# Inner recurrence: per-head key products and per-chunk state products on four 32-row tiles

**Profile.** One profiled execution on the slowest core, in us unless ns is written; L12 is line 12 of the kernel. 1 busy time (PEld: TensorE's weight loads), 2 busy tenths in 40 slices (PEclk: granted clock), 3 DMA queues, 4 the chain that ended last, 5 costly groups with the idle time before them and its releaser, 6 DMA issues. The chain is left out here.

```text
span 2339.6 us, 38349 instructions
## 1 busy us (share of the span) xinstructions
PE 2235.0 (96%) x15560; PEld 1588.2 (68%) x15560; DVE 1815.1 (78%) x2359; ACT 916.0 (39%) x1305; POOL 428.4 (18%) x404
## 2 busy tenths in 40 slices
PE   5999999999998999999999999999989999979887
PEld 4888888888884555555555555555477889868676
DVE  4899999999998887877778787878746767662676
ACT  3323333233334455455455455545424232423321
POOL 0555555554533100000000000000030000024000
PEclk9999999999998999999999999999999999989898
DMA  6656566565545433343444333443220000070100
GB/s 162 190 190 202 195 195 202 190 207 180 177 158 196 128 121 120 124 126 118 126 119 120 121 125 118 127 123 119 66 68 19 1 1 1 1 252 5 50 1 18
DMA packets 152847, 278.56 MB, mean 119 GB/s; under 512 B 16224, under 2 KB 28512, under 8 KB 152672
## 3 DMA queue, kind: packets, MB, share of 16 engines
q1 hardware_dynamic: 152672, 276.11, 37.5%
HBM read 165.69 MB, written 110.36 MB: 118 GB/s over the span
## 5 line engine op out<-in xcount | busy, mean ns | idle before, releaser
L528 DVE TENSOR_TENSOR sums<-sums,probs 128x1024 f32<-128x1024 f32 x496 | 607.2, 1225 | 174.6 <-ACT probs L561 174.3
L561 ACT ACTIVATE probs<-sc 128x1024 f32<-128x1024 f32 x512 | 488.3, 1028 | 452.0 <-PE sc L587 452.0
L327 DVE TENSOR_REDUCE maxima<-sc 128x2 f32<-128x1024 f32 x512 | 598.0, 1225 | 51.6 <-PE sc L366 51.6
L384 PE MATMUL work_k<-ctxT,wkv 64*128 64x512 f32 x2304 | 612.0, 390 | 3.8 <-ACT ctxT L334 3.8
L386 PE MATMUL work_v<-wkv,ctxT 64*128 64x512 f32 x2304 | 612.0, 390 | 0.0
L386 PEld LDWEIGHTS work_v<-wkv,ctxT 64*128 64x128 f32 x2304 | 425.8, 185 | 79.5
L599 PE MATMUL po<-probs,v 128*64 128x512 f32 x2048 | 467.5, 598 | 0.0
L384 PEld LDWEIGHTS work_k<-ctxT,wkv 64*128 64x128 f32 x2304 | 425.8, 185 | 6.3 <-ACT ctxT L334 5.4
L584 PE MATMUL sc<-q,k_hi 64*128 64x512 f32 x2048 | 419.4, 407 | 0.7 <-ACT max_rows L554 0.7
L599 PEld LDWEIGHTS po<-probs,v 128*64 128x64 f32 x2048 | 135.7, 136 | 267.1 <-issue 196.5
L584 PEld LDWEIGHTS sc<-q,k_hi 64*128 64x128 f32 x2048 | 192.1, 185 | 145.0 <-issue 102.2
(11 more groups left out here) (235 smaller groups left out, 2354.5 us busy)
## 6 DMA issues: line engine op xcount, KB each, us to landing
keys_hi<-k_hi SPq DMA_DIRECT2D x128, 256.0 KB, 2.0
keys_lo<-k_lo SPq DMA_DIRECT2D x128, 256.0 KB, 2.4
values<-v_out SPq DMA_DIRECT2D x32, 1024.0 KB, 4.8
k_hi<-keys_hi SPq DMA_DIRECT2D x128, 256.0 KB, 2.7
k_lo<-keys_lo SPq DMA_DIRECT2D x128, 256.0 KB, 3.0
v<-values SPq DMA_DIRECT2D x128, 256.0 KB, 2.7
ctx_raw<-in_ctx SPq DMA_DIRECT2D x32, 768.0 KB, 9.6
w_raw<-in_L_attn_w SPq DMA_DIRECT2D x8, 1024.0 KB, 13.1
```

The lines of the kernel that those rows point to most:

```text
L327: dve.tensor_reduce(t.maxima[:, j, qt, :, g], sc[:, m % 2], AX.X, ALU.max).then_inc(sc_free, 1)
L384: k = pe.matmul(work_k[:, pair % 2, :], t.wkv[upper, a, c, g * P:(g + 1) * P], ctxT[upper, j % 2, b, c, :], start=first, stop=last)
L528: dve.tensor_tensor(s, s, probs[:, i % PS], ALU.add).then_inc(sum_dve, 1)
L561: act.activation(probs[:, i % PS], sc[:, i % SS], ACT.Exp, scale=SCALE).then_inc(p_done, 1)
```

**Starting point.**

- time, median of 3 runs (lowest to highest): 2343.17 us (2341.39 to 2345.66)
- profiled execution: time, span of the trace: 2341.38 us, 2339.6 us
- PE busy over the span: 2235.0 us (96%)
- DVE, ACT busy: 1815.1 us (78%), 916.0 us (39%)
- the recurrence in the trace: about 1767 to 2062 us
- third block: from its first key product to the next block's: 1916.82 to about 1990 us
- 1918 to 1963 us (the levels): PE, DVE, ACT busy: 44.72, 34.58, 22.80 us, clock 1.00
- after the recurrence: TensorE idle before the matmul at 2066.02 us: 3.47 us
- two products on 64-row tiles in the attention stage (L386 rows 64 to 127, L384 rows 0 to 63): start at 502.10 and 502.11 us, 0.39 us each; the next two at 502.33 and 502.34 us

**Task.**

```python
def _ttt_linear(x, wq, wk, wv, wo, lr_scale):        # x 1 x 512 x 512, 16 heads of 32
    q, k, v = (x @ w.T split by head for w in (wq, wk, wv))
    eff_lr = INNER_LR * lr_scale
    def step(W, qkv_t):
        q_t, k_t, v_t = qkv_t
        out_t = einsum('bhij,bhj->bhi', W, q_t)
        err = einsum('bhij,bhj->bhi', W, k_t) - v_t
        W = W - eff_lr * einsum('bhi,bhj->bhij', err, k_t)
        return W, out_t
    _, outs = scan(step, zeros(B, H, 32, 32), (q, k, v))
    return outs @ wo.T
...
x = x + cross_attention(layernorm(x), ctx_768)       # 16 heads of 64, 8192 context rows
x = x + ttt_block(layernorm(x))                      # x + _ttt_linear(...), then a GELU MLP
x = x + fp4_gated_ffn(x)
```

**Patch.** The key and query copies go. The keys are scaled once for all tokens (`k_rate`), and the products of one head use only that head's 32 rows, so each group `f` takes four products on four row tiles in place of one product of 512 columns. Head `h` now writes PSUM bank `h`, for all four groups, so a bank is complete only when the last group is done; the ScalarE copies go by head, and what follows waits for all four. The `kz` copies go too: the products with `z` and `u0` use only the chunk's 32 rows, with `f` as the outer loop, so the banks of `m` and `p` are complete in the last round. The masks over heads, the levels and the state chain stay.

```diff
@@ -981,10 +981,9 @@
         sb = lambda name, shape: ctx.enter_context(nc.sbuf_tensor(name, shape, F32))
         sem = lambda name: t.semaphores.enter_context(nc.semaphore(name))
         quad = lambda name: sb(name, [P, FT, HF * P])
-        k_bd, q_bd, kk, gm, x, y, tt, bm, tmp = (
-            quad(n) for n in ("k_bd", "q_bd", "kk", "gm", "x_inv", "y_inv", "t_lvl", "b_lvl", "tmp_lvl"))
+        kk, gm, x, y, tt, bm, tmp = (quad(n) for n in ("kk", "gm", "x_inv", "y_inv", "t_lvl", "b_lvl", "tmp_lvl"))
+        k_rate = sb("k_rate", [P, FT, N])
         k_eta = sb("k_eta", [P, D])
-        kz = sb("kz", [P, NC, D])
         u0 = sb("u0", [P, FT, P])
         z = sb("z", [P, FT, P])
         zT = sb("zT", [P, FT, P])
@@ -996,8 +995,8 @@
         lo = ctx.enter_context(nc.psum_tensor("tr_lo", [P, 4, 512], F32))
         up = ctx.enter_context(nc.psum_tensor("tr_up", [P, 4, 512], F32))
         S_ = {n: sem(f"tr_{n}") for n in (
-            "bd", "kk_full", "kk_out", "kq_full", "gm_out", "y1", "b_lvl", "t_full", "t_out", "d_full", "y_out",
-            "xT_full", "x_out", "kq_out", "uz_full", "u0_out", "z_out", "zT_full", "zT_out", "k_eta", "kz", "m_full", "w_base", "m_out",
+            "k_rate", "kk_full", "kk_out", "kq_full", "gm_out", "y1", "b_lvl", "t_full", "t_out", "d_full", "y_out",
+            "xT_full", "x_out", "kq_out", "uz_full", "u0_out", "z_out", "zT_full", "zT_out", "k_eta", "m_full", "w_base", "m_out",
             "p_full", "p_out", "w_full", "w_out", "zw_full", "u_out", "qw_full", "o1_out", "in_full", "in_out", "w_carry", "tmpy")}
         ident4 = t.ident[:].unsqueeze(1).broadcast_to([P, 4, P])
         four = lambda ap: ap.rearrange("p (h d) -> p h d", h=4)
@@ -1015,20 +1014,22 @@
             for tok in range(TT):
                 s = slice(tok * P, (tok + 1) * P)
 
+                wait("k_rate", FT)
+                if tok:
+                    wait("in_out", 4 * tok)
                 for f in range(FT):
-                    wait("bd", 2 * HF * (FT * tok + f + 1))
-                    if tok:
-                        wait("in_out", 4 * tok)
-                    pe.matmul(lo[:, f, :], t.k_fm[:, f, s], k_bd[:, f, :], start=True, stop=True)\
-                      .then_inc(S_["kk_full"], 1)
-                    pe.matmul(up[:, f, :], t.k_fm[:, f, s], q_bd[:, f, :], start=True, stop=True)\
-                      .then_inc(S_["kq_full"], 1)
+                    for to, right, full in ((lo, t.k_fm, "kk_full"), (up, t.q_fm, "kq_full")):
+                        for h in range(HF):
+                            own = slice(h * TD, (h + 1) * TD)
+                            mm = pe.matmul(to[:, h, f * P:(f + 1) * P], k_rate[own, f, s], right[own, f, s], start=True, stop=True)
+                            if f == FT - 1:
+                                mm.then_inc(S_[full], 1)
                 for n in range(NL):
 
                     for f in range(FT):
                         if n == 0:
                             wait("y1", tok * FT + f + 1)
-                            wait("kk_out", tok * FT + f + 1)
+                            wait("kk_out", (tok + 1) * HF)
                         else:
                             wait("y_out", (tok * NL + n - 1) * FT + f + 1)
                         for h in range(HF):
@@ -1045,7 +1046,7 @@
                     for f in range(FT):
                         wait("t_out", (tok * NL + n) * FT + f + 1)
                         if n == 0:
-                            wait("kq_out", tok * FT + f + 1)
+                            wait("kq_out", (tok + 1) * HF)
                         for h in range(HF):
                             r = slice(h * P, (h + 1) * P)
                             mm = pe.matmul(up[:, f, r], x[:, f, r], tt[:, f, r], start=True, stop=True)
@@ -1065,16 +1066,19 @@
                 wait("zT_out", tok + 1)
                 wait("u0_out", (tok + 1) * FT)
 
-                for c in range(NC):
-                    wait("kz", tok * NC + c + 1)
-                    for f in range(FT):
-                        mm = pe.matmul(lo[:, c, f * P:(f + 1) * P], z[:, f, :], kz[:, c, f * P:(f + 1) * P],
-                                       start=True, stop=True)
-                    mm.then_inc(S_["m_full"], 1)
-                    for f in range(FT):
-                        mm = pe.matmul(up[:, c, f * P:(f + 1) * P], kz[:, c, f * P:(f + 1) * P], u0[:, f, :],
-                                       start=True, stop=True)
-                    mm.then_inc(S_["p_full"], 1)
+                wait("k_eta", tok + 1)
+                for f in range(FT):
+                    own = slice(f * P, (f + 1) * P)
+                    for c in range(NC):
+                        r = slice(c * CH, (c + 1) * CH)
+                        mm = pe.matmul(lo[:, c, own], z[r, f, :], k_eta[r, own], start=True, stop=True)
+                        if f == FT - 1:
+                            mm.then_inc(S_["m_full"], 1)
+                    for c in range(NC):
+                        r = slice(c * CH, (c + 1) * CH)
+                        mm = pe.matmul(up[:, c, own], k_eta[r, own], u0[r, f, :], start=True, stop=True)
+                        if f == FT - 1:
+                            mm.then_inc(S_["p_full"], 1)
                 wait("m_out", (tok + 1) * NC)
                 wait("p_out", (tok + 1) * NC)
 
@@ -1118,12 +1122,12 @@
         def _(act):
             wait = lambda s, v: act.wait_ge(S_[s], v) if v else None
             for tok in range(TT):
-                for f in range(FT):
-                    wait("kk_full", tok * FT + f + 1)
-                    act.activation(kk[:, f, :], lo[:, f, :], ACT.Copy).then_inc(S_["kk_out"], 1)
-                for f in range(FT):
-                    wait("kq_full", tok * FT + f + 1)
-                    act.activation(gm[:, f, :], up[:, f, :], ACT.Copy).then_inc(S_["kq_out"], 1)
+                for h in range(HF):
+                    wait("kk_full", tok * HF + h + 1)
+                    act.activation(kk[:, :, h * P:(h + 1) * P], four(lo[:, h, :]), ACT.Copy).then_inc(S_["kk_out"], 1)
+                for h in range(HF):
+                    wait("kq_full", tok * HF + h + 1)
+                    act.activation(gm[:, :, h * P:(h + 1) * P], four(up[:, h, :]), ACT.Copy).then_inc(S_["kq_out"], 1)
                 for n in range(NL):
                     for f in range(FT):
                         wait("xT_full", (tok * NL + n) * FT + f + 1)
@@ -1150,14 +1154,6 @@
             wait = lambda s, v: dve.wait_ge(S_[s], v) if v else None
             dve.memset(w[:, 0, :], 0.0).then_inc(S_["w_carry"], 1)
 
-            def own_columns(tok, f):
-
-                for src, dst in ((t.k_fm, k_bd), (t.q_fm, q_bd)):
-                    for h in range(HF):
-                        dve.tensor_scalar(dst[:, f, h * P:(h + 1) * P], src[:, f, tok * P:(tok + 1) * P],
-                                          t.quarter[:, h:h + 1], t.eta_col[:, f:f + 1], ALU.mult, ALU.mult)\
-                           .then_inc(S_["bd"], 1)
-
             def level_squares(tok, n):
 
                 for f in range(FT):
@@ -1172,12 +1168,12 @@
                    .then_inc(S_["u_out"], 1)
 
             for f in range(FT):
-                own_columns(0, f)
+                dve.tensor_scalar(k_rate[:, f, :], t.k_fm[:, f, :], t.eta_col[:, f:f + 1], None, ALU.mult).then_inc(S_["k_rate"], 1)
             for tok in range(TT):
 
                 for f in range(FT + 1):
                     if f < FT:
-                        wait("kk_out", tok * FT + f + 1)
+                        wait("kk_out", (tok + 1) * HF)
                         dve.tensor_tensor(four(tmp[:, f, :]), four(kk[:, f, :]), spread(t.up1), ALU.mult)\
                            .then_inc(S_["tmpy"], 1)
                     if f:
@@ -1191,17 +1187,12 @@
                     for f in range(FT):
                         wait("d_full", (tok * NL + n) * FT + f + 1)
                         dve.tensor_tensor(y[:, f, :], y[:, f, :], up[:, f, :], ALU.subtract).then_inc(S_["y_out"], 1)
-                    if tok + 1 < TT:
-                        own_columns(tok + 1, n)
 
                 dve.tensor_tensor(k_eta[:].rearrange("p (h d) -> p h d", h=TH),
                                   t.vk[:, tok, :, TD:2 * TD],
                                   t.eta_row[:].unsqueeze(2).broadcast_to([P, TH, TD]), ALU.mult).then_inc(S_["k_eta"], 1)
-                wait("k_eta", tok + 1)
-                for c in range(NC):
-                    dve.tensor_scalar(kz[:, c, :], k_eta[:], t.quarter[:, c:c + 1], None, ALU.mult).then_inc(S_["kz"], 1)
                 for f in range(FT):
-                    wait("kq_out", tok * FT + f + 1)
+                    wait("kq_out", (tok + 1) * HF)
                     dve.tensor_tensor(four(gm[:, f, :]), four(gm[:, f, :]), spread(t.upper), ALU.mult)\
                        .then_inc(S_["gm_out"], 1)
                 for c in range(NC):
```

**Forecast.** TensorE was taken to set the pace in the recurrence's levels, unchanged; the change acts at two hand-overs a block. Keys +4, state -1 and clock +11 gave +14 us: 2357 us, range 2341 to 2374, slower 0.73.

**After the run.**

| | before | after |
|---|---|---|
| time, median of 6 runs (lowest to highest) | 2342.36 us (2341.39 to 2345.66) | 2352.27 us (2351.01 to 2354.16) |
| profiled execution, span | 2341.38 us, 2339.6 us | 2351.01 us, 2349.2 us |

A forecast was written before the change was run, and what follows sets the result against it.

The forecast's parts named there:

- Do the four row tiles run together?: Key and state products: four 64-row tiles overlap, so 64 128-column instructions take 2 to 3 us, not 7.1 in a row.
- State hand-over: State products to chain product: products shrink to 2 to 3 us, eight masks (5.5 us) follow; -1 us over four blocks.
- Key hand-over: First key product to first level product: copies and masks no longer overlap products; 10.6 to 11.2 us, +4 us together.
- The reason given for the first block: First block's key products: no loss of 1 to 1.7 us there, because the eight-fold masked copies go.
- Clock: All eight hand-overs: TensorE idles 4 to 5 us, then slow stretches of 2 to 4 us cost 1 to 2 each; +11 us.
- The copies taken from VectorE: Levels: the copies removed, 2.2 us a level, lay beside a busy TensorE and give nothing.
- Rivals: Hand-overs: no tile overlap, +4 to 5 us each, about 2376 us; full overlap and steady clock, 2342 us (same 0.17, faster 0.10).

**Why the prediction was right, and which of its terms were not.**

The main cause: the change makes TensorE wait 4.8 us for VectorE's masks ahead of each state chain, its granted clock falls to 0.50 (1.2 GHz), and each chain takes 14.0 us instead of 11.2. That is 11.5 us over the four blocks. The recurrence as a whole grew by 8.3 us, since the rest of the change gives 3.3 us back on balance. Filling that idle time with four products that nobody reads brought every chain back to 11.16 us and the kernel to 2339.1 us, 0.13% under the kernel before (interval 0.04 to 0.23%), where the change alone took 2352.3.

**Direction and total.** The forecast was 2357 us, slower; measured were 2352.27. The mechanism was the one forecast: products become short, the masks don't, and the clock falls in the gap. That the totals lie so close is in part luck, since two of the terms below missed in opposite directions.

**Do the four row tiles run together?** The forecast said 2 to 3 us for 64 instructions. They took 1.8 us: eight groups of eight start 0.22 us apart, where 64 full-height instructions of the same 128 columns took 7.1 us. Overlap was complete, fourfold. TensorEngine Tiling (Array Packing) in the Trainium skill, section Overview, Theoretical Speedup, gives up to fourfold for a dimension of at most 32, and the trace agrees.

**State hand-over.** Forecast: -1 us over four blocks. Measured: -5.6 us (8.24 to 6.84 us, four times). This term was mis-sized twice over. The products ended earlier than thought, and the first mask starts 1.9 us after the first product, at the early end of what was forecast. And the eight masks, each 0.68 us long, start 0.60 us apart when nothing holds VectorE: the first at 1896.73, the last at 1900.93. The sum had taken durations where it needed the distance of starts. The masks also no longer wait behind the `gm` masks. TensorEngine Tiling (Array Packing) in the Trainium skill, section Performance Considerations, PSUM Bottleneck, says that tiling speeds up TensorE but not what empties PSUM; the trace agrees, since 5.3 us came off the products (7.1 to 1.8) and only 1.4 us off the hand-over, a quarter.

**Key hand-over.** Forecast: +1 to +1.7 us a block but less in the first, +4 in all. Measured from the first key product to the first level product: +0.6 us in each of three blocks and -2.2 in the first, -0.5 in all. Nearly all of the 0.6 is clock: in the two blocks of the run with both idle times filled in which the clock held, the way took 9.49 us, against 9.47 in the kernel before. Again the distance of starts was the error: four copies took 2.06 us and not 2.4, and VectorE's operations followed each other every 0.60 us. The order of events was right: a bank per head is complete only in the last group, so copies and masks no longer overlap the products, and all that the shorter products win is spent there. The reason given for the first block, that its masked copies go, was not what counted in the profiled execution: the kernel before ran most of that block's key products at a granted clock of 0.50 to 0.66, which cost it 3.0 us there against its other blocks. The last masked copy ended at 1775.4 us, before its product was due.

**Clock.** Forecast: falls at all eight hand-overs, 1 to 2 us each, +11 us. Measured: low behind all eight. At seven it fell in the idle time of the hand-over; at the first block's keys it had fallen already while the last key products ran, behind an idle of 3.67 us ahead of them that the kernel before has too (4.08 us). The chains lost 2.8 to 2.9 us each, 11.5 in all, the levels 0.6 to 0.8 each, 2.8 in all, and the stretches from first transpose to first level product 0.55 each, 2.2 in all. Against this stand 2.8 us by which the slow clock held up the first block's key products more in the kernel before than in the changed one. Together that is +13.8 us. The forecast took one size for all. What a fall costs depends on what runs in the slow microseconds: the chain is bound by TensorE throughout, and nearly 6 us of it ran at half speed, while the transposes behind the key products are spaced by VectorE and hide most of theirs.

**The copies taken from VectorE.** The forecast that 2.2 us a level give nothing held: the levels are no shorter anywhere, at 33.92 us with a full clock in either form. VectorE's busy time fell by 38 us over the kernel, and the kernel became slower.

At full clock the hand-overs together come to -5.5 us (-5.6 for the state, +0.1 for the keys) against a forecast of +3, and the clock to +13.8 against +11: the first error, 8.5 us, is why the time is 5 us under the forecast, and the second took part of it back.

**Rivals.** The forecast gave 2376 us if the tiles didn't overlap at all, with 4 to 5 us more at both hand-overs of a block. Two hand-overs in four blocks make that 32 us or more, about 2376 us without any clock term; with its own 11 us for the clock it would be 2386 us or more. The overlap was complete, so nothing hangs on it. That the row tiles themselves slow what follows is refuted for the chain: with masks held back in the kernel before, without any row tile, TensorE idled 5.09 us and its first chain instructions took 2.04 us, the same as in the changed kernel. With only the key products tiled, the chain stayed at 11.17 us and the kernel took 2347.5; with only the state products tiled it took 2345.7. TensorE: Matmul & The Clock Gate in the Trainium skill, section HAM oscillation — how this bites in real kernels, tells of a matmul kernel in which every wait between bursts of matmuls brings the low clock back; the trace agrees for the changed kernel, at the seven hand-overs that begin at full clock (idle 3.8 to 4.8 us).

**Open.** What the key half would give with a steady clock was not settled. With fills in both idle times the clock still fell at the transposes in two of four blocks, and the kernel took 2339.5 us, the same as with one. From the two blocks in which it held, key hand-over, way to the level and levels take 43.41 us against 43.39 before: no gain in sight beyond the first block. There the size of the gain rests on how far the slow clock reaches into the kernel before: the same key instructions took 9.95 us in its profiled execution and 8.40 to 8.67 in three other runs that kept them. Why the clock falls at some short waits and not at others stays open too.

**What to carry to other kernels.**

Ask of every faster product what TensorE will do with the time. If the next step waits for another engine, the gap can lower the clock for the work behind it, and the loss (2.9 us a block here) can exceed the gain (1.4 us); price it by what runs in the slow stretch, at its full length. Where a step that another engine paces comes ahead of a chain bound by TensorE, unread products into a bank that is already free can hold the clock, and here they turned a loss of 10 us into a gain of 3; with the state half alone they turned a loss of 4 us into a gain of 6.

**What the runs showed that was not expected.**

The clock also fell without any long idle time. With both idle times filled it fell in one block while transposes ran in bursts 0.55 us apart (TensorE busy 1.00 of 2 us just before), and with the key half alone after a window that was 1.80 us busy and partway into one that was 1.31 us busy. It fell at that same place, the start of the state products, in one block of a run without any row tile, the kernel before with its masks held back, and cost 1.6 us there each time. How long a fall lasted also varied from block to block with the same instructions: with the state products alone tiled, the chain took 12.55 to 14.01 us in one execution. A fill that covers most of a gap is thus no guarantee; behind the one ahead of the chain all twelve chains of three kernels' profiled executions ran at 11.16 or 11.17 us, while the one ahead of the transposes held the clock in two blocks of four.

Consecutive VectorE and ScalarE operations of 0.68 and 0.60 us start 0.60 and 0.49 us apart when nothing holds them. For a row of them the distance of starts is the price.
